# Graph attention on one Trainium2 core: values weighed between the query products, scores transposed inside the adding up, block words read a round ahead

## Chip, cores, metric

One core of a Trainium2 chip (trn2). The program is one launch of a four-layer graph network; the metric is the device time of the whole launch in microseconds, the median over runs. In what follows PE is TensorE, DVE is VectorE, ACT is ScalarE, POOL is GpSimd and SP is SyncE.

## What is computed

The network has 3125 nodes of 256 features and 50000 edges, and alternates graph layers with feed-forward layers. The change lies in the edge attention of the second graph layer, for 8 heads of 32:

```
q, k, v = projections of xn, (n, H, DH) each
ep = ef @ We + be
scores = einsum('ehd,ehd->eh', q[dst], k[src] + ep[:, None, :]) * scale
scores = scores * ew[:, None]
m = segment_max(scores, dst)
ex = exp(scores - m[dst])
s = segment_sum(ex, dst)
out = segment_sum((ex / s[dst])[:, :, None] * v[src], dst)
```

## The kernel before, in words

`attend` works on edges sorted by target, in tiles of 128 edges. 8 tiles (W) are a block, there are 49 blocks (NB), and a block's 8 tiles are handled as 4 pairs (QT), numbered q. Each engine has a program of its own, a loop of NB + 1 rounds written out; round i does the query products of block i and the softmax and sums of block i - 1. The engines meet through semaphores that count.

- POOL gathers keys and values of a block (`got`, three buffers, 8 indirect DMAs, L2230), makes one half of the one-hot matrix `pick` (L2234) when the block before has had its query products, and from block 3 on scatters two tiles of another layer's data (L636) until 64 are done. A gather waits until the block three before has been weighed.
- PE, in the order of a round: `turn_` transposes edge attributes (`T`, L2276); `expand(i, q)` multiplies `pick` by the packed queries into `qx` (L2299), four products for each of the pair's two tiles; `project_` makes the edge projection (`ep`, L2283); `turn_back` transposes exponentials, denominators and maxima of block i - 1 back (`back`, L2312); `turn_scores` transposes the scores of block i (`sT`, L2306); `add_up` multiplies the values of block i - 1 with the matrix `same` into `total` (L2321).
- The window of the queries that a tile needs is not known beforehand. Four tiles' block numbers are packed in one word of `block_of`; PE's sequencer reads it into a register (`value_load`, L2292, a TENSOR_LOAD) ahead of the pairs 0 and 2, and shifts it.
- DVE, in a round: `keys` (L2403) adds the edge projection to the keys, `stabilise` (L2409 to L2413) takes running maxima out of `sT`, `multiply(i, q)` (L2420) multiplies the keys with `qx`, `mask` (L2436) makes `same`, `denominators` (L2424) sums, `score` reduces and scales (L2428, L2431), `weigh` (L2445) multiplies the values with the weights, in four pieces, and `picks` (L2397) makes the other half of `pick`.
- ACT copies `T` out (L2354), takes the exponential (L2359), copies the weights (L2364) and, once the store of the block before has landed, the tails (L2366), and then evacuates `total` pair by pair (L2372). SP stores `out` (1088 KB a block) and loads the tables.

The waits that matter here: `expand(i, q)` waits for `multiply` two pairs back, `add_up` of pair q for the weighing of pair q and the evacuation two pairs back, `turn_scores` for the score, `turn_back` for the denominators, `expand(i + 1, 0)` for both halves of `pick`. Instructions of one engine start in the order of its program.

Of the kernel before, what the change touches and what calls it, by code (L numbers as in the profile page):

```python
# [22 lines left out]
NT = 25  # L23
# [3 lines left out]
GT = 4  # L27
# [17 lines left out]
FIELD = 32  # L45
# [2117 lines left out]
def attend(K, name, a, packed, kv, side):  # L2163
# [11 lines left out]
    NB = ET // W  # L2175
    QT = W // 2
# [3 lines left out]
    with S.ctx:  # L2180
# [35 lines left out]
        with nc.Block() as block:  # L2216
# [51 lines left out]
            def _(pe):  # L2268
# [17 lines left out]
                def expand(b, q):  # L2286
                    if q == 0:
                        pe.wait_ge(picked, b + 1)
                        pe.wait_ge(picked_far, b + 1)
                    if q % 2 == 0:  # L2290
                        g = 2 * b + q // 2
                        word.append(pe.value_load(K.block_of[0:1, g:g + 1], min_val=0, max_val=FIELD ** GT - 1))  # L2292
                    await_(pe, multiplied, QT * b + q - 1)
                    for j in range(2):
                        first = ((word[-1] >> (5 * (q % 2 * 2 + j))) & (FIELD - 1)).with_bounds(min_val=0, max_val=NT - 1)
                        at = slice((2 * q + j) * EP, (2 * q + j + 1) * EP)
                        for h in range(2):
                            for x in range(2):
                                ins = pe.matmul(qx[q % 2][:, j, :], pick[h][:, at], packed[x][:, bass.ds(first + h, 1), :].rearrange("p o n -> p (o n)"),  # L2299
                                                start=(h == 0 and x == 0), stop=(h == 1 and x == 1))  # L2300
                    ins.then_inc(qx_ready, 1)
# [10 lines left out]
                        ins = pe.transpose(back[:, k * W * HEADS:(k + 1) * W * HEADS], x[:, :], K.ident[half, half])  # L2312
                    ins.then_inc(returned, 1)

                def add_up(b):
                    pe.wait_ge(masked, b + 1)
                    for q in range(QT):
                        pe.wait_ge(weighed, QT * b + q + 1)
                        await_(pe, evacuated, QT * b + q - 1)
                        for j in range(2):  # L2320
                            ins = pe.matmul(total[q % 2][:, j, :], same[:, 2 * q + j, :], V[:, 2 * q + j, :], start=True, stop=True)  # L2321
                        ins.then_inc(summed, 1)

                word = []
                for h in range(2):
                    turn_(0, h)
                    project_(0, h)
                for i in range(NB + 1):
                    if i + 1 < NB:
                        turn_(i + 1, 0)  # L2330
                    if i < NB:
                        expand(i, 0)
                        expand(i, 1)
                    if i + 1 < NB:
                        project_(i + 1, 0)
                        turn_(i + 1, 1)
                    if i > 0:
                        turn_back(i - 1)
                    if i < NB:
                        expand(i, 2)  # L2340
                        expand(i, 3)
                    if i + 1 < NB:
                        project_(i + 1, 1)
                    if i < NB:
                        turn_scores(i)
                    if i > 0:
                        add_up(i - 1)

            @block.scalar
            def _(act):  # L2350
# [37 lines left out]
            def _(dve):  # L2388
# [47 lines left out]
                    dve.tensor_tensor(same[:, :, :], rel[b % 3][:, :].rearrange("p (j e) -> p j e", j=W),  # L2436
                                      over(K.rel_col[:, b * W:(b + 1) * W].unsqueeze(2), [EP, W, EP]), ALU.is_equal).then_inc(masked, 1)

                def weigh(b):
                    dve.wait_ge(weights_ready, b + 1)  # L2440
                    for q in range(QT):
                        await_(dve, summed, QT * (b - 1) + q + 1)
                        tiles = slice(2 * q, 2 * q + 2)
                        w = weight[:, 2 * q * HEADS:(2 * q + 2) * HEADS].rearrange("p (j h) -> p j h", h=HEADS)
# [4 lines left out]
                for i in range(NB + 1):  # L2449
# [11 lines left out]
                        denominators(i - 1)  # L2461
                    if i < NB:
                        multiply(i, 2)
                        multiply(i, 3)
                        score(i)
                    if i > 0:
                        weigh(i - 1)
                    if i + 1 < NB:
                        picks(i + 1)

# [715 lines left out]
```

## Time and profile before

| | |
|---|---|
| median of three runs | 6575.56 us (6562.96 to 6594.83) |
| the profiled execution | 6545.38 us, its span 6543.6 us |
| busy over the span | PE 4313.1 us, DVE 3755.4, POOL 3016.8, ACT 1661.8 |
| mean granted PE clock | 0.809 of full speed |
| DMA | 606.11 MB, mean 93 GB/s |

The rows below come from the profiled execution. Times in them are microseconds from the span's start, durations in microseconds too unless a row says ns. "Idle before" is time in which the engine did nothing ahead of the instruction, with what ended it; "issue" means that no semaphore explains it. Words such as `a_qx` are the tiles of the attention stage. `H` stands for one of the three gather buffers and for the weighed values, which lie in one space. Each fp32 matmul shows as two records. A granted clock of 1.00 is 2.4 GHz and 0.50 is 1.2 GHz.

### The profile page before, as it was taken

Reading aid. Unit: us, or ns where it says so; the run is one execution under the profiler, and the core shown is the slowest. Engines: PE = TensorE matmul, PEld = TensorE weight load, DVE = VectorE, ACT = ScalarE, POOL = GpSimd, SP = SyncE. Lnnn points to the kernel's source line nnn. Section 1 sums busy time; section 2 is a strip of 40 time slices with the busy share of each in tenths; the row PEclk is TensorE's granted clock in tenths of the full one; section 3 lists DMA queues with packets and bytes.
Section 4 is the critical chain, followed back from the end, with each engine's and each line's share of the span. In section 5 each row is a group of like instructions: output and inputs, shape, how many; then the busy total and the mean of one; then the engine's idle time right before and its main releaser. Section 6 shows DMA issues by size and latency. Waiting matters only on the chain. (4 is left out here: it accounts for less than half of the span.)

```text
span 6543.6 us, 78977 instructions
## 1 busy us (share of the span) xinstructions
PE 4313.1 (66%) x24756; PEld 3752.8 (57%) x24756; DVE 3755.4 (57%) x8243; ACT 1661.8 (25%) x2155; POOL 3016.8 (46%) x2769
## 2 busy tenths in 40 slices
PE   0125888887365999754888783385938787179964
PEld 0124666666245888643666662383628787177864
DVE  7864888888333444533666663640067777743344
ACT  2312333333112121101222221111216565412211
POOL 0004777777545777005777654255527473230000
PEclk9757998999676999876777776696968898598977
DMA  9204555555202222025666663003312121001200
GB/s 104 4 26 130 180 181 175 180 181 177 81 21 57 61 62 61 9 77 158 204 191 205 193 196 105 17 1 93 97 31 80 58 78 47 23 4 56 67 7 28
DMA packets 544882, 606.11 MB, mean 93 GB/s; under 512 B 257025, under 2 KB 456877, under 8 KB 543214
## 3 DMA queue, kind: packets, MB, share of 16 engines
q1 hardware_dynamic: 400793, 340.34, 19.0%
q0 software_dynamic: 143808, 262.13, 14.0%
q8 instruction: 163, 2.67, 0.2%
q14 instruction: 118, 0.97, 0.1%
HBM read 409.18 MB, written 212.53 MB: 95 GB/s over the span
## 5 line engine op out<-in xcount | busy, mean ns | idle before, releaser
L636 POOL DMA_INDIRECT dense<-copies,cell x784 | 884.7, 1128 | 578.0 <-POOLq L100 321.2
L1295 POOL DMA_INDIRECT m_got<-mB,m_at x392 | 412.0, 1051 | 138.4 <-issue 138.4
L960 POOL DMA_INDIRECT t_trec<-natural,edge x392 | 399.7, 1020 | 161.9 <-issue 119.2
L1295 POOL DMA_INDIRECT m_got<-mA,m_at x392 | 403.1, 1028 | 132.4 <-issue 121.8
L1470 PE MATMUL m_prod<-m_W,m_xT 128*128 128x256 f32 x1568 | 390.8, 392 | 0.0
L1470 PEld LDWEIGHTS m_prod<-m_W,m_xT 128*128 128x128 f32 x1568 | 281.7, 189 | 77.8 <-issue 47.4
L2230 POOL DMA_INDIRECT a_got<-aKV,idx x256 | 264.4, 1033 | 99.1 <-issue 75.3
L1812 PE MATMUL t_hp<-t_T,t_w1l 128*128 128x320 f32 x1280 | 290.6, 314 | 25.8 <-DVE t_c2b L1745 24.1
L2299 PE MATMUL a_qx<-as_packedl,a_pick 128*128 x784 | 268.2, 361 | 59.6 <-issue 58.1
L2321 PE MATMUL a_total<-H,a_same 128*128 128x256 f32 x784 | 291.2, 549 | 13.9 <-issue 12.4
L1729 DVE CAST t_hidl<-t_hid 128x640 fp32r<-128x640 f32 x160 | 84.8, 530 | 342.6 <-ACT t_hid L1860 336.5
L1460 PE MATMUL m_tp<-ident,m_xn 128*128 128x128 f32 x784 | 131.6, 323 | 219.2 <-DVE m_xn L1402 219.1
L1424 ACT ACTIVATE m_act<-m_pre 128x1024 f32<-128x1024 f32 x98 | 103.6, 1057 | 670.1 <-DVE m_pre L1362 670.1
L2321 PEld LDWEIGHTS a_total<-H,a_same 128*128 128x128 f32 x784 | 220.6, 290 | 78.9 <-issue 31.0
L1860 ACT ACTIVATE t_hid<-t_hp,t_c 128x640 f32<-128x640 f32 x160 | 127.1, 794 | 545.5 <-PE t_hp L1812 545.5
L1460 PEld LDWEIGHTS m_tp<-ident,m_xn 128*128 128x128 f32 x784 | 108.8, 168 | 248.1 <-issue 245.4
L2299 PE MATMUL a_qx<-as_packedr,a_pick 128*128 x784 | 248.6, 332 | 0.0
L2372 ACT ACTIVATE a_out<-a_total 128x512 f32<-128x512 f32 x196 | 117.0, 597 | 484.0 <-PE a_total L2321 484.0
L1837 PE MATMUL t_y<-t_w2l,t_hidl 128*125 128x256 f32 x800 | 235.7, 295 | 0.6 <-DVE t_hidr L1730 0.6
L2299 PEld LDWEIGHTS a_qx<-as_packedl,a_pick 128*128 128x128 f32 x784 | 186.5, 238 | 79.3 <-issue 72.4
L1812 PEld LDWEIGHTS t_hp<-t_T,t_w1l 128*128 128x128 f32 x1280 | 215.9, 193 | 26.0 <-issue 26.0
L1837 PE MATMUL t_y<-t_w2r,t_hidl 128*125 128x256 f32 x800 | 230.3, 288 | 0.0
(769 smaller groups left out, 14082.4 us busy)
## 6 DMA issues: line engine op xcount, KB each, us to landing
sums<-a_out SPq DMA_DIRECT2D x49, 1088.0 KB
sums<-m_out SPq DMA_DIRECT2D x98, 512.0 KB, 3.7
dense<-m_blank SPq DMA_DIRECT2D x196, 195.3 KB
s_w<-in_L_ffn_w SPq DMA_DIRECT2D x16, 1024.0 KB
g1b_count<-dense SPq DMA_DIRECT2D x75, 183.1 KB
g2b_count<-dense SPq DMA_DIRECT2D x75, 183.1 KB
rec<-t_trec POOLq DMA_DIRECT2D x28, 476.0 KB, 5.4
dense<-copies,cell POOLq DMA_INDIRECT x784, 3.3
```

The lines of the kernel that those rows point to most:

```text
L636: pool.indirect_dma_start(K.dense[k], bass.IndirectOffsetOnAxis(ap=K.cell[k][:, t:t + 1], axis=0), K.copies[:, t:t + 1], None, bounds_chec ...
L960: pool.indirect_dma_start(self.got[slot][:, j, :], None, self.K.natural, bass.IndirectOffsetOnAxis(ap=self.K.edge[:, t:t + 1], axis=0)).th ...
L1295: pool.indirect_dma_start(got[slot][m][:, j, :], None, tables[m], bass.IndirectOffsetOnAxis(ap=at[slot][:, j, c:c + 1], axis=0)).then_inc( ...
L1460: ins = pe.transpose(turnedp[:, k, j, 0:EP], xn[slot][:, j, k * 128:(k + 1) * 128], K.ident[:, :])
L1470: ins = pe.matmul(prod[:, j, :], xT[:, k, j, :], W2[:, k, :], start=False, stop=True, skip_group_check=True)
L1812: ins_ = pe.matmul(hp[f % 2][:, half, 0:HW], w, x, start=(i == 0), stop=(i == len(pairs) - 1))
L1837: ins_ = pe.matmul(y[:, t, :], x, w, start=False, stop=True, skip_group_check=True)
L1860: act.activation(hid[f % 2][:, :].rearrange("p (h w) -> p h w", h=2), hp[f % 2][:, :, 0:HW], func, bias=c1[slot][:, f:f + 1]).then_inc(h_u ...
L2230: pool.indirect_dma_start(got[b % 3][:, j, :], None, kv, bass.IndirectOffsetOnAxis(ap=K.idx[1][:, t, 0:1], axis=0)).then_inc(gathered[b % ...
L2299: ins = pe.matmul(qx[q % 2][:, j, :], pick[h][:, at], packed[x][:, bass.ds(first + h, 1), :].rearrange("p o n -> p (o n)"), start=(h == 0 ...
L2321: ins = pe.matmul(total[q % 2][:, j, :], same[:, 2 * q + j, :], V[:, 2 * q + j, :], start=True, stop=True)
L2372: act.activation(out[:, 2 * q:2 * q + 2, 0:D], total[q % 2][:, :, :], ACT.Copy).then_inc(evacuated, 1)
```

## The change

Three things move, and nothing is computed otherwise. The two word loads of a block are issued by PE's sequencer one round ahead (`load_words`). DVE weighs pairs 0 to 2 of block i - 1 between `multiply(i, 2)` and `multiply(i, 3)`, and pair 3 ahead of `score(i)`; before, all four came behind the score. PE adds up pairs 0 to 2 ahead of the words and of `turn_scores(i)`, and pair 3 behind it.

```diff
                 def expand(b, q):
...
-                    if q % 2 == 0:
-                        g = 2 * b + q // 2
-                        word.append(pe.value_load(K.block_of[0:1, g:g + 1], min_val=0, max_val=FIELD ** GT - 1))
                     await_(pe, multiplied, QT * b + q - 1)
                     for j in range(2):
-                        first = ((word[-1] >> (5 * (q % 2 * 2 + j))) & (FIELD - 1)).with_bounds(min_val=0, max_val=NT - 1)
+                        first = ((words[b][q // 2] >> (5 * (q % 2 * 2 + j))) & (FIELD - 1)).with_bounds(min_val=0, max_val=NT - 1)
...
-                def add_up(b):
+                def add_up(b, quarters):
                     pe.wait_ge(masked, b + 1)
-                    for q in range(QT):
+                    for q in quarters:
...
+                def load_words(b):
+                    words[b] = [pe.value_load(K.block_of[0:1, g:g + 1], min_val=0, max_val=FIELD ** GT - 1) for g in (2 * b, 2 * b + 1)]
+
+                load_words(0)
...
                     if i + 1 < NB:
                         project_(i + 1, 1)
+                    if i > 0:
+                        add_up(i - 1, range(0, 3))
+                    if i + 1 < NB:
+                        load_words(i + 1)
                     if i < NB:
                         turn_scores(i)
                     if i > 0:
-                        add_up(i - 1)
+                        add_up(i - 1, range(3, QT))
...
-                def weigh(b):
+                def weigh(b, quarters):
                     dve.wait_ge(weights_ready, b + 1)
-                    for q in range(QT):
+                    for q in quarters:
...
                     if i < NB:
                         multiply(i, 2)
+                    if i > 0:
+                        weigh(i - 1, range(0, 3))
+                    if i < NB:
                         multiply(i, 3)
+                    if i > 0:
+                        weigh(i - 1, range(3, QT))
+                    if i < NB:
                         score(i)
-                    if i > 0:
-                        weigh(i - 1)
```

DVE, from the denominators of a round to the picks at its end, in a middle round of the loop. Before:

```order
L2424 SCALAR_TENSOR_TENSOR a_den<-a_table,a_ex 64x128
L2420 TENSOR_TENSOR a_got<-a_got,a_qx 128x2x256 x2
L2428 TENSOR_REDUCE a_dots<-a_got 128x64
L2431 SCALAR_TENSOR_TENSOR a_scores<-a_dots,fk 128x64
L2445 TENSOR_TENSOR H<-H,a_weight 128x512 x4
L2397 TENSOR_SCALAR a_pick<-a_rel,a_column 128x1024
```

and of the changed kernel, at the same place:

```order
L2430 SCALAR_TENSOR_TENSOR a_den<-a_table,a_ex 64x128
L2426 TENSOR_TENSOR a_got<-a_got,a_qx 128x2x256
L2451 TENSOR_TENSOR H<-a_got,a_weight 128x512 x3
L2426 TENSOR_TENSOR a_got<-a_got,a_qx 128x2x256
L2451 TENSOR_TENSOR H<-a_got,a_weight 128x512
L2434 TENSOR_REDUCE a_dots<-a_got 128x64
L2437 SCALAR_TENSOR_TENSOR a_scores<-a_dots,fk 128x64
L2403 TENSOR_SCALAR a_pick<-a_rel,a_column 128x1024
```

The four weighings (`a_weight`) have moved from behind the scores to between and behind the last two multiplies.

PE, from the last projection of a round (`a_ep`) to the first transposes of the next (`a_T`). Before:

```order
L2283 MATMUL a_ep<-a_We,a_attrT 128x32 x4
L2306 MATMUL a_sT<-ident,a_scores 64x128
L2321 MATMUL a_total<-H,a_same 128x256 x8
L2276 MATMUL a_T<-ident,a_attr 64x128 x4
L2292 TENSOR_LOAD block_of
```

and of the changed kernel:

```order
L2283 MATMUL a_ep<-a_We,a_attrT 128x32 x4
L2318 MATMUL a_total<-H,a_same 128x256 x6
L2324 TENSOR_LOAD block_of
L2324 ISA x2
L2324 TENSOR_LOAD block_of
L2324 ISA x2
L2303 MATMUL a_sT<-ident,a_scores 64x128
L2318 MATMUL a_total<-H,a_same 128x256 x2
L2276 MATMUL a_T<-ident,a_attr 64x128 x4
```

The scores' transpose now has six of the eight products of the adding up, and both word loads (with the ISA rows that check and split a word), ahead of it.

PE, from `turn_back` to the first expansion behind it (the REGISTER_ALU row is its first). Before:

```order
L2312 MATMUL a_back<-ident,a_ex 128x64
L2312 MATMUL a_back<-ident,a_den 128x64
L2312 MATMUL a_back<-ident,a_most 128x64
L2292 TENSOR_LOAD block_of
L2292 ISA x2
```

and of the changed kernel:

```order
L2309 MATMUL a_back<-ident,a_ex 128x64
L2309 MATMUL a_back<-ident,a_den 128x64
L2309 MATMUL a_back<-ident,a_most 128x64
L2296 REGISTER_ALU
L2296 ISA
```

The load that stood between `turn_back` and the expansion is gone from there.

## Rows read from the trace of the kernel before

**Rows 1.** windows of the attention loop: us, busy of each engine, PEclk, DMA share, GB/s

```profile
3042.30:3701.60 659.30, 529.69 (x2568) 442.74 (x2568) 451.57 (x609) 138.64 (x303) 461.43 (x371) 0.76 0.64 197
3701.60:3973.10 271.50, 217.65 (x1040) 181.22 (x1040) 184.85 (x253) 56.30 (x124) 143.62 (x117) 0.76 0.60 186
```

**Rows 2.** waits, 3100 to 3900: total us, times, longest

```profile
DVE a_got L2420 <- PE a_qx L2299: 164.3, 84, 4.0
POOL a_pick L2234 <- PE a_qx L2299: 122.2, 41, 4.4
...
DVE H L2420 <- PE a_qx L2299: 81.9, 39, 4.0
```

**Rows 3.** timeline of TensorE, one round: start, us, instruction, idle before

```profile
3420.09 0.27 PE L2312 MATMUL a_back<-ident,a_ex 64*128 64x64 f32 x1 [0.21 <-DVE a_den L2424]
...
3421.51 0.58 PE L2299 MATMUL a_qx<-as_packedl,a_pick 128*128 x1 [1.03 <-issue]
...
3425.04 1.08 PE L2283 MATMUL a_ep<-a_We,a_attrT 64*128 64x32 f32 x8
3428.47 0.42 PE L2306 MATMUL a_sT<-ident,a_scores 128*64 128x128 f32 x1 [2.36 <-DVE a_scores L2431]
3429.13 6.58 PE L2321 MATMUL a_total<-H,a_same 128*128 128x256 f32 x16 [0.24 <-issue]
...
3435.91 0.36 PE L2299 MATMUL a_qx<-as_packedl,a_pick 128*128 x1
```

**Rows 4.** timeline of VectorE, the same round

```profile
3423.62 0.69 DVE L2420 TENSOR_TENSOR a_got<-a_got,a_qx 128x512 f32<-128x512 f32 x1 [3.59 <-PE a_qx L2299]
3425.15 0.69 DVE L2420 TENSOR_TENSOR a_got<-a_got,a_qx 128x512 f32<-128x512 f32 x1 [0.84 <-PE a_qx L2299]
3425.87 2.29 DVE L2428 TENSOR_REDUCE a_dots<-a_got 128x64 f32<-128x2048 f32 x1
...
3428.33 2.51 DVE L2445 TENSOR_TENSOR H<-a_got,a_weight 128x512 f32<-128x512 f32 x4
3430.76 0.86 DVE L2397 TENSOR_SCALAR a_pick<-a_rel,a_column 128x1024 fp32r<-128x1024 bf16 x1
...
3434.94 0.28 DVE L2413 SCALAR_TENSOR_TENSOR a_less<-a_most,a_sT 64x128 f32<-64x128 f32 x1
3437.21 0.69 DVE L2420 TENSOR_TENSOR H<-H,a_qx 128x512 f32<-128x512 f32 x1 [1.99 <-PE a_qx L2299]
...
3439.55 0.41 DVE L2424 TENSOR_TENSOR_SCAN a_den<-a_table,a_ex 64x128 f32<-64x128 f32 x1
```

**Rows 5.** sequencer's loads: TENSOR_LOAD durations at 3414.5, at 3420.1

```profile
L2292 PEldq TENSOR_LOAD <-block_of x1: 305/305/305, 3414.5 to 3414.5; - x1
...
L2292 PEldq TENSOR_LOAD <-block_of x1: 877/877/877, 3420.1 to 3420.1; - x1
```

**Rows 6.** windows around those two loads (DMA share is the last but one)

```profile
3413.65:3415.65 2.00, 2.00 (x9) 1.57 (x8) 1.90 (x5) 1.06 (x2) 1.67 (x2) 0.78 0.68 166
3419.58:3421.58 2.00, 0.76 (x7) 0.36 (x5) 0.45 (x2) 0.81 (x2) 1.39 (x3) 0.94 1.05 369
```

**Rows 7.** timeline of GpSimd, one round

```profile
3405.88 2.85 POOL L2234 TENSOR_SCALAR a_pick<-a_rel,a_column 128x1024 fp32r<-128x1024 bf16 x1 [2.40 <-PE a_qx L2299]
...
3412.00 1.09 POOL L2230 DMA_INDIRECT H<-aKV,idx  x1 [0.30 <-issue]
...
3421.48 0.95 POOL L2230 DMA_INDIRECT H<-aKV,idx  x1 [0.30 <-issue]
```

**Rows 8.** timeline of ScalarE: its copy behind the store

```profile
3423.17 0.28 ACT L2366 ACTIVATE a_out<-a_back 128x128 f32<-128x128 f32 x1 [2.43 <-DMA sums<-a_out]
```

**Rows 9.** landing of three gathers that start between 3400.0 and 3402.5

```profile
DMA to landing us min/median/max: 6.9/6.9/7.0
```

**Rows 10.** TensorE and VectorE where the clock stayed up at first

```profile
3402.37 0.38 PE L2299 MATMUL a_qx<-as_packedl,a_pick 128*128 x1 [0.98 <-issue]
...
3403.87 0.69 DVE L2420 TENSOR_TENSOR a_got<-a_got,a_qx 128x512 f32<-128x512 f32 x1 [2.93 <-PE a_qx L2299]
```

More of the change, by code:

```diff
@@ L2322, in add_up @@
                         ins.then_inc(summed, 1)
-                word = []
+                words = {}
+                def load_words(b):
+                    words[b] = [pe.value_load(K.block_of[0:1, g:g + 1], min_val=0, max_val=FIELD ** GT - 1) for g in (2 * b, 2 * b + 1)]
+                load_words(0)
                 for h in range(2):
```

## The prediction

> **What bounds the kernel now.** Only one loop of the program is touched, the attention loop of 49 rounds, so I read the windows of that loop first, then its waits, then one round on each engine, then the word loads.
>
> The windows [rows 1] lie between the score transposes of round 0 and round 48: 659.30 + 271.50 = 930.8 us for 48 rounds, 19.39 us each (659.30/34 and 271.50/14 both give 19.39). In a round TensorE is busy 747.34/48 = 15.6 us, VectorE 636.41/48 = 13.3, GpSimd at most 461.43/34 = 13.6. No engine is full, and the granted clock is 0.76, a mixture of the two levels. So a round is a circle of waits. The waits [rows 2] name it: in 41 rounds VectorE waits 164.3 + 81.9 = 246.2 us for query products (6.0 a round), and GpSimd 122.2 (3.0 a round) for the same line.
>
> One round [rows 3, 4], counted from the start of turn_back at 3420.09. The reader is to see three things. TensorE's second pair of expansions starts at 3421.51, 1.42 later, after 1.03 of idle that no semaphore explains ("issue"). VectorE then multiplies at 3423.62 and 3425.15, reduces, scores, and only then weighs (four in 2.51 us at 3428.33). TensorE sits 2.36 us until the score, transposes it at 3428.47, and only then adds up (6.58 us), so that the next expansion starts at 3435.91. Circle: products, score, transpose, adding up, products.
>
> **The 1.03 us.** It is the word load of expand(i, 2). The sequencer's TENSOR_LOAD took 0.877 us there, right behind turn_back, with nothing queued before TensorE; the one of expand(i, 0) took 0.305 while the adding up still ran, and no idle shows at 3435.91 [rows 3, 5]. The dear one stands where the DMA engines' share is 1.05, the cheap one where it is 0.68 [rows 6].
>
> **The change, step by step,** on the same round, turn_back at 0. All durations are [rows 3, 4], at that round's clock.
> 1. Word load gone from behind turn_back: second expansions start at 0.4 instead of 1.42. Multiply(2) at 0.4 + (3423.62 - 3421.51) = 2.5; products of expand(3) ready at 0.4 + 3.64 = 4.05.
> 2. VectorE puts the weighs (2.51/4, about 0.61 apart) into what were waits of 3.59 and 0.84 us: multiply(2) to 3.1, three weighs to 4.95, multiply(3) to 5.55, weigh to 6.15, reduce and score (3425.87 to 3428.33, 2.46) to 8.65. The score is not sooner (it was 3428.33 - 3420.09 = 8.24); but nothing is left behind it: picks, keys and stabilise take 3430.76 to 3435.22, 4.46, so they end at 13.1 instead of 15.1.
> 3. TensorE: expansions and projection end at 0.4 + (3426.12 - 3421.51) = 5.0. Three quarters of the adding up, 4.9 us, fill the old 2.36 us wait and end at 9.9; the score, ready at 8.65, is transposed at 9.9. That step costs 0.66 (3428.47 to 3429.13); the last quarter and the turn take 6.78 - 4.9 = 1.9, so the expansion starts at 12.4 instead of 15.8. Its first product comes 1.30 later (3435.91 to 3437.21), at 13.7.
> 4. Both word loads now stand behind the quarter's third pair, in front of the transpose. I take 1.05 us each with its checks (the dear row), 2.1 together: that part of the adding up lasts 1.65 us and its instructions are queued ahead, so up to 0.5 shows at the transpose; at the cheap row nothing does. Behind the waiting sequencer stand the transpose, the last quarter and the next expansion. I take half, 0.25.
> 5. From the first multiply to the end of the denominators 3437.21 to 3439.96, 2.75. So the next turn_back is at 13.7 + 0.25 + 2.75 = 16.7.
>
> With the clock at the upper level the second expansions give their first product 1.50 us after their start instead of 2.11 [rows 10]; then VectorE alone sets the circle: 13.1 - 0.6 + 2.75 = 15.3. So **circle A** is 15.3 to 16.7 us.
>
> **What is late next.** Two other circles come up from below.
> **Circle B**, GpSimd: from a pick to the end of the last gather before the next pick, 3405.88 to 3422.43, 16.55 us [rows 7]. The side scatters sit in it (two, 3408.73 to 3412.00, some 3.0 us) in 32 of the first 34 rounds and in none of the last 14, where B is 13.6.
> **Circle C**, landing: a pick to the last gather's start 15.6 us [rows 7]; that gather lands 7.0 later [rows 9]; keys and stabilise 3.6, multiplies to denominators 2.75, turn_back and expansions 4.2, release of the pick 0.15: together 33.3 for two rounds, 16.65 each, without scatters 15.1. Today it is hidden, since keys come some 9 us after the last gather's start. Each us of later landing adds half a us.
> The transfers of a round stay the same: 0.64 x 19.39 = 12.4 us of all engines, a share of 0.75 at 16.6 us. I let landing grow by 1 us for it: 17.15.
>
> **Sum.** 34 rounds at 17.15: 34 x 2.24 = 76 us. 14 rounds without scatters at 16.5 (circle A, nearer its slow end, since the new order still idles before turn_back): 14 x 2.89 = 40 us. Together 116. The profiled execution took 6545.4 us; so 6429. That execution lies 30 us below the median of the three runs shown, 6575.56, which is the measure of the result: 6575.6 - 116 = **6460**. Nothing outside the loop changes; the hoisted load before round 0 costs 2.1 us at most.
>
> **Rivals.**
> - *The clock stays up* (0.10). For it: the long idle is filled. Against: the shown round had 1.03 and 2.36 us of idle, and the new one still has about 1 to 1.5. Then A is 15.3 and landing stays at 7.0: 34 x 2.74 + 14 x 4.09 = 150 us, 6425. The Trainium skill ("TensorE: Matmul & The Clock Gate", A second HAM failure mode) says that small idle times between groups of matmuls make the clock go back and forth; by that rule, and the trace's 0.76 agrees, it does not stay up, and this rival falls.
> - *Contention eats half* (0.12). Gathers, the 1088 KB store and the tables now always overlap. Landing at 10 us instead of 7.0 gives circle C 18.15, and 17.8 without scatters through longer issue: 34 x 1.24 + 14 x 1.6 = 65, with TensorE at its lower level most of the time 18.5 all over: 43 us. 6510 to 6533.
> - *No gain* (0.04). Both loads hold the whole line up and their cover is gone: 2.1 at the transpose on top of A, 16.45 + 2.1 = 18.55, and 19.0 or more if also each load takes longer than 0.877. 6557 to 6575.
> - *Slower* (0.03). ScalarE copies the tails only when the store of the round before has landed, 2.43 us of idle, done 3.36 after turn_back [rows 8]. The evacuations stand behind that copy, the third pair of the adding up behind the first evacuation, and now the transpose behind the third pair; before, it stood ahead. The first sum is ready at 5.0 + 1.65 = 6.65, so there are 3.3 us of room. From there each us counts in full. To lose 0.5% (33 us, 0.7 a round) the copy must eat the gain of 116/48 = 2.4 too, and come 3.3 + 2.4 + 0.7 = 6.4 us later than now. Speaks for it: that the DMA share rises; against: nothing near such a size.
> - *My forecast* (0.71): its own range 6430 to 6505.
>
> **Numbers.** 33 us, 0.5%, is about what a measurement of this kernel can tell from no change; 6543 is the border. Faster: 0.71 + 0.10 + most of 0.12, 0.91 in all. Same: 0.06. Slower: 0.03. The range takes the clock rival's 6425 and reaches into contention at 6522.
>
> **What would show it.** In the new profile: no "issue" idle behind turn_back; rounds of 16.5 to 17.2 us, and shorter ones in the last 14; VectorE's wait for products down from 6.0 to about 3 to 4 us a round; TensorE's idle before the transpose under 1; GpSimd's wait before its pick near 0 while there are scatters; new short waits of keys for gathers. TENSOR_LOAD pairs of 2 us with idle before the transpose would show step 4 wrong; keys waiting more than 1 us a round, or 7.0 grown to 10, would show the landing term wrong; a granted clock over 0.9 would speak for the first rival. All of it is wrong if VectorE waits for the weights before its first weigh.

## The result and the profile after

| | before | after |
|---|---|---|
| median | 6569.26 us (6560.04 to 6594.83, 4 runs) | 6408.4 us (6402.98 to 6411.48, 4 runs) |
| profiled execution, its span | 6545.38, 6543.6 | 6402.98, 6401.2 |
| loop, 48 rounds | 930.8 us | 770.2 us |

The ratio is 0.9748, 95% interval 0.9719 to 0.9778: 161 us gained, where I forecast 116 and a range whose fast end was the clock rival's 6425. The direction was right and the size wrong. The loop alone gives 930.8 - 770.2 = 160.6 us. The two profiled spans differ by only 142.4, since the attention stage starts 14 to 16 us later in the profile of after (stages ahead of it vary between executions) and before's profiled execution lay 24 us under its median.

The windows of the same loop, the answer to [rows 1], with the same columns:

```profile
3057.90:3613.20 555.30, 471.61 (x2581) 393.88 (x2581) 482.64 (x613) 145.71 (x306) 452.17 (x371) 0.88 0.73 233
3613.20:3828.10 214.90, 181.74 (x1040) 151.35 (x1040) 184.80 (x252) 58.49 (x124) 152.08 (x116) 0.92 0.73 235
```

555.3/34 = 16.33 us a round with scatters and 214.9/14 = 15.35 without. Before, both kinds took 19.39, and no engine's own work was the limit. Now GpSimd's is in the rounds with scatters, as its timeline below shows; in the others VectorE is busy 184.80/14 = 13.2 us of 15.35. The granted clock has risen from 0.76 to 0.88 and 0.92. VectorE's busy time has risen as well, from 636.4 to 667.4 us, though it does the same work; that comes back below.

The waits of after, the answer to [rows 2], between 3100 and 3800:

```profile
PE a_sT L2303 <- DVE a_scores L2437: 60.2, 34, 2.3
...
DVE a_got L2426 <- PE a_qx L2296: 53.5, 31, 2.2
PE a_back L2309 <- DVE a_den L2430: 46.0, 43, 2.0
...
DVE H L2426 <- PE a_qx L2296: 29.3, 15, 2.5
...
POOL a_pick L2234 <- PE a_qx L2296: 14.5, 12, 1.7
...
DVE a_got L2409 <- DMA a_got<-aKV,idx: 1.2, 1, 1.2
...
DVE H L2409 <- DMA H<-aKV,idx: 0.5, 2, 0.3
```

VectorE's wait for query products has fallen to 53.5 + 29.3 = 82.8 us, about 2 a round (6.0 before), GpSimd's to 14.5 us in all. Keys wait for gathers 1.7 us in all of this stretch. What is left is TensorE waiting for VectorE.

One round on TensorE, the answer to [rows 3]:

```profile
3407.63 0.27 PE L2309 MATMUL a_back<-ident,a_ex 64*128 64x64 f32 x1 [0.28 <-DVE a_den L2430]
...
3407.95 0.39 PE L2296 MATMUL a_qx<-as_packedl,a_pick 128*128 x1
...
3410.69 1.07 PE L2283 MATMUL a_ep<-a_We,a_attrT 64*128 64x32 f32 x8
3411.69 3.01 PE L2318 MATMUL a_total<-H,a_same 128*128 128x256 f32 x12
3416.94 0.30 PE L2303 MATMUL a_sT<-ident,a_scores 128*64 128x128 f32 x1 [2.23 <-DVE a_scores L2437]
3417.07 1.07 PE L2318 MATMUL a_total<-H,a_same 128*128 128x256 f32 x4
...
3423.86 0.27 PE L2309 MATMUL a_back<-ident,a_ex 64*128 64x64 f32 x1 [1.49 <-DVE a_den L2430]
```

From turn_back at 3407.63 to turn_back at 3423.86 it is 16.23 us. The expansion starts 0.32 after turn_back with no idle. Three quarters of the adding up take 3.01 us, not 4.9, and the granted clock of the whole round is 1.00. They end 7.1 us after turn_back, and the score comes only at 9.3; so the old idle time before the transpose is still there, 2.23 us, only with work moved in ahead of it. Over the stretch above it is 60.2 us in some 44 rounds, 1.4 a round. Not every round is like this one: the next adding up, at 3429.21, takes 4.45 us.

The same round on VectorE, the answer to [rows 4], with the keys ahead of it:

```profile
3401.23 2.28 DVE L2409 TENSOR_TENSOR a_got<-a_got,a_ep 128x2048 f32<-128x2048 f32 x1
...
3409.35 0.69 DVE L2426 TENSOR_TENSOR a_got<-a_got,a_qx 128x512 f32<-128x512 f32 x1 [1.77 <-PE a_qx L2296]
3409.95 1.89 DVE L2451 TENSOR_TENSOR H<-H,a_weight 128x512 f32<-128x512 f32 x3
3411.76 0.68 DVE L2426 TENSOR_TENSOR a_got<-a_got,a_qx 128x512 f32<-128x512 f32 x1
3412.36 2.07 DVE L2451 TENSOR_TENSOR H<-H,a_weight 128x512 f32<-128x512 f32 x1
3414.35 2.27 DVE L2434 TENSOR_REDUCE a_dots<-a_got 128x64 f32<-128x2048 f32 x1
3416.66 0.23 DVE L2437 SCALAR_TENSOR_TENSOR a_scores<-a_dots,fk 128x64 f32<-128x64 f32 x1
```

The order is the one that the change asks for. The fourth weigh takes 2.07 us, the three ahead of it 0.6 apart. Beside it runs GpSimd's pick. Timeline of GpSimd, the answer to [rows 7]:

```profile
3395.53 0.95 POOL L2230 DMA_INDIRECT a_got<-aKV,idx  x1 [0.30 <-issue]
3396.53 2.86 POOL L2234 TENSOR_SCALAR a_pick<-a_rel,a_column 128x1024 fp32r<-128x1024 bf16 x1
...
3412.74 2.88 POOL L2234 TENSOR_SCALAR a_pick<-a_rel,a_column 128x1024 fp32r<-128x1024 bf16 x1
```

Pick to pick is 16.21 us with no wait before the pick: GpSimd is full in such a round. (Starts and ends on GpSimd are rough.) The sequencer's word loads, all of the loop, the answer to [rows 5]:

```profile
L2324 PEldq TENSOR_LOAD <-block_of x98: 296/297/497, 3032.6 to 3811.2; - x98
```

Median 0.297 us, where I had taken 1.05 each.

### The profile page after: what moved, and what is told of

Its sections match the earlier page's. It is cut to its first block and busy times, and to the rows that moved or that the text cites. A ratio compares the mean times of both kernels' runs of the same rounds, so it can differ in the third digit from the quotient of the medians.

```text
span 6401.2 us, 79024 instructions
## 1 busy us (share of the span) xinstructions
PE 4230.8 (66%) x24756; PEld 3684.5 (58%) x24756; DVE 3787.0 (59%) x8243; ACT 1669.6 (26%) x2155; POOL 3024.5 (47%) x2769
## 5 line engine op out<-in xcount | busy, mean ns | idle before, releaser
L2296 PE MATMUL a_qx<-as_packedl,a_pick 128*128 x784 | 254.5, 348 | 1.9 <-POOL a_pick L2234 1.7
L1837 PE MATMUL t_y<-t_w2l,t_hidr 128*125 128x256 f32 x800 | 231.2, 289 | 0.0
L2296 PE MATMUL a_qx<-as_packedr,a_pick 128*128 x784 | 230.4, 312 | 0.0
L2318 PE MATMUL a_total<-H,a_same 128*128 128x256 f32 x784 | 228.3, 437 | 1.6 <-issue 1.1
L936 PE MATMUL g2b_out<-g_lead,g2b_big 125*125 125x258 f32 x625 | 181.4, 290 | 47.7 <-DVE g2b_small L877 30.3
```

Of the source, the lines that this page charges most:

```text
L936: pe.matmul(out(u), big[n % SLOTS][:, at], lead[:, t, :], start=(t == 0 and gat), stop=False, skip_group_check=True)
L1837: ins_ = pe.matmul(y[:, t, :], x, w, start=False, stop=True, skip_group_check=True)
```

## The experiments

Loop lengths first, from the windows between the first and the last transpose of scores, and the ratio to the kernel before with its interval. A loop length comes from one profiled execution, a ratio from at least four; so the two can differ by some 20 us. "Round with scatters" is the mean of the first 34 rounds; in scatters_doubled only 16 of them have any, and in the two spread kernels every round from block 3 on has one or two.

| kernel | loop us | round with, without scatters | granted clock | ratio |
|---|---|---|---|---|
| before | 930.8 | 19.39, 19.39 | 0.76 | 1 |
| weighs_alone | 977.0 | 20.35, 20.37 | 0.72 | 1.0088 [1.0071, 1.0105] |
| adding_alone | 952.9 | 19.87, 19.80 | 0.75 | 1.0042 [1.0026, 1.0058] |
| words_alone | 816.7 | 16.99, 17.07 | 0.84 | 0.9848 [0.9832, 0.9865] |
| weighs_and_adding | 801.2 | 16.86, 16.29 | 0.84 | 0.9803 [0.9787, 0.9819] |
| dummy_products | 870.5 | 18.17, 18.04 | 0.85 | 0.9901 [0.9874, 0.9927] |
| store_late | 871.9 | 18.12, 18.28 | 0.84 | 0.9922 [0.9896, 0.9947] |
| after | 770.2 | 16.33, 15.35 | 0.89 | 0.9748 [0.9719, 0.9778] |
| loads_behind_first_expansions | 848.0 | 17.72, 17.53 | 0.85 | 0.9851 [0.9831, 0.9871] |
| scatters_doubled | 797.2 | 17.14, 15.33 | 0.86 | 0.9787 [0.9762, 0.9812] |
| scatters_spread | 764.9 | 15.93, 15.94 | 0.88 | 0.9743 [0.9726, 0.976] |
| mask_behind_sums | 772.0 | 16.67, 14.65 | 0.93 | 0.9757 [0.9736, 0.9778] |
| mask_behind_sums_spread | 767.8 | 15.99, 16.01 | 0.93 | 0.9763 [0.9735, 0.979] |
| both_picks | 759.8 | 15.86, 15.75 | 0.88 | 0.9737 [0.9718, 0.9755] |
| both_picks_mask | 696.7 | 14.56, 14.39 | 0.97 | 0.9633 [0.9615, 0.965] |

### The three parts, one by one

**words_alone**: the kernel before, with only the words read ahead.

```diff
                         project_(i + 1, 1)
+                        load_words(i + 1)
                     if i < NB:
                         turn_scores(i)
```

> Only the word loads move: both are read a round ahead, in front of the scores' transpose; weighing and adding up stay as before. Circle theory (the three moves act on one circle of waits): the 1.03 us of idle behind turn_back goes, the loads fall into the 2.36 us that TensorE waits for the score anyway, so a round drops from 19.39 to about 18.3 us and the launch by 50 us (ratio 0.992). Rival (the gain of the changed kernel comes from the word loads in the main): 100 us or more. Rival (the gain comes from the clock): the granted clock of the loop rises from 0.76 to over 0.85 with the idle gone.

The loop became 114 us shorter, the median 94 us, nearly double what I expected. The clock rival's sign, over 0.85, was missed by little: 0.84. Timeline of TensorE:

```profile
3443.97 1.07 PE L2283 MATMUL a_ep<-a_We,a_attrT 64*128 64x32 f32 x8
3447.40 0.30 PE L2303 MATMUL a_sT<-ident,a_scores 128*64 128x128 f32 x1 [2.35 <-DVE a_scores L2434]
3448.07 5.39 PE L2318 MATMUL a_total<-H,a_same 128*128 128x256 f32 x16 [0.37 <-issue]
```

The idle time before the transpose is still 2.35 (2.36 in [rows 3]). The idle time that went is 1.15 us a round before any expansion, 55 us in all. The rest goes with TensorE's work at a higher clock: the median of the adding up over the loop fell from 6.07 to 5.38 us.

**weighs_alone**: only VectorE's part; TensorE still adds up behind the transpose.

```diff
                         multiply(i, 2)
+                    if i > 0:
+                        weigh(i - 1, range(0, 3))
                     if i < NB:
                         multiply(i, 3)
+                    if i > 0:
+                        weigh(i - 1, range(3, QT))
+                    if i < NB:
                         score(i)
-                        weigh(i - 1)
```

> Only VectorE's order moves (three weighs between the last two multiplies, the fourth ahead of the score). Circle theory: the weighs no longer fit into the waits entirely, the score comes 1.2 to 1.4 us later, and TensorE still adds up behind it, so a round takes 20.6 us: 60 us slower (ratio 1.009). Rival (the weighs fill waits and cost nothing): within 15 us of before, or faster.

**adding_alone**: only TensorE's part; VectorE still weighs behind the score.

```diff
+                    if i > 0:
+                        add_up(i - 1, range(0, 3))
                     if i < NB:
                         turn_scores(i)
...
-                        add_up(i - 1)
+                        add_up(i - 1, range(3, QT))
```

> Only TensorE's order moves (pairs 0 to 2 added up ahead of the scores' transpose); the weighs stay behind the score, so the adding up still waits for them. Circle theory: nothing is gained, a round takes 19.4 to 19.9 us, 0 to 25 us slower (ratio 1.000 to 1.004). Rival (filling TensorE's wait is what pays): 50 us faster or more.

Timeline of TensorE:

```profile
3412.14 5.46 PE L2321 MATMUL a_total<-H,a_same 128*128 128x256 f32 x12 [3.02 <-issue]
3417.39 0.42 PE L2306 MATMUL a_sT<-ident,a_scores 128*64 128x128 f32 x1
```

The idle time has only moved from the transpose to the adding up, which waits for the weighings.

**weighs_and_adding**: both of them, words as before.

> Both moves together, the word loads left where they were. Circle theory: the two only pay together; a round is that of the changed kernel plus the 1.1 us of the load behind turn_back, partly hidden by GpSimd's circle of 16.2 us while there are scatters: 17.0 with, 16.5 without, 120 us faster than before (ratio 0.982). Rival (the three parts add): the sum of the two single results, no gain.

Each order alone makes the kernel 0.4 to 0.9% slower; together they gain 2.0%, all three within what was expected. The two moves are one change: each fills the gap that the other leaves. The words add 0.5% to that, not 1.5%. Rounds without scatters fall with them from 16.29 to 15.35 us, but those with scatters only from 16.86 to 16.33, where GpSimd is full; and only 20 of the 48 loads behind turn_back took 0.7 us or more in weighs_and_adding.

### The word loads

In weighs_and_adding the load behind turn_back is dear in some rounds and cheap in others, which shows what it depends on. Two rounds, sequencer's loads and then SyncE's queue:

```profile
L2292 PEldq TENSOR_LOAD <-block_of x1: 1025/1025/1025, 3434.4 to 3434.4; - x1
...
L2292 PEldq TENSOR_LOAD <-block_of x1: 303/303/303, 3451.4 to 3451.4; - x1
```

```profile
3430.75 0.38 SPq L2256 DMA_DIRECT2D sums<-a_out  x1
...
3446.36 0.38 SPq L2256 DMA_DIRECT2D sums<-a_out  x1
```

The dear load starts 3.6 us after the 1088 KB store was issued, the cheap one 5.0 after. Over the rounds of this kernel, loads 3.6 to 4.4 us behind a store take 0.73 to 1.25 us and those 5.0 or more behind take 0.30, but for two of 0.57 and 0.61. One more does not fit: the very last load, 3.68 us behind a store, took 0.30. In the kernel after, both loads stand late in the round, some 9 us or more behind the store's issue. The theory "store" says that a load under the store is dear; the rival says that it is the place behind turn_back or the DMA engines' share at large.

**loads_behind_first_expansions**: the kernel after, the two loads earlier in the round, under the store.

```diff
+                    if i + 1 < NB:
+                        load_words(i + 1)
                     if i + 1 < NB:
                         project_(i + 1, 0)
...
-                    if i + 1 < NB:
-                        load_words(i + 1)
                     if i < NB:
                         turn_scores(i)
```

> The changed kernel, with both word loads of the next block moved from in front of the scores' transpose to behind the first two expansions. They then run 2 to 3 us after the store of the sums was issued, while SyncE issues nothing. Store theory (a word load is slow while the 1088 KB store is being read out of SBUF, which takes some 4.5 us from its issue): the loads take 0.8 to 1.2 us each instead of 0.30. SyncE theory (they are slow while SyncE issues the table loads): 0.30 each. Either way projection, turns and turn_back stand behind them; since turn_back waits 1.1 us for the denominators, the cost is 0 to 0.7 us a round with slow loads (0 to 35 us against the changed kernel), none with fast ones.

The loads between 3100 and 3900:

```profile
L2324 PEldq TENSOR_LOAD <-block_of x90: 307/1121/1485, 3105.0 to 3885.2; - x90
```

0.99 and 1.36 us (medians of the first and the second), idle of 107.6 us before the projections (between 3100 and 3800), and 78 us lost in the loop against after. The theory stands; the price is above the 0 to 35 us that I gave, again since idle time also lowered the clock (0.89 to 0.85).

**store_late**: the kernel before; SyncE issues the store only after turn_back of the next round.

```diff
+                    if b + 1 < NB:
+                        sp.wait_ge(returned, b + 2)
```

> The kernel before, with the store of a block held back until the next turn_back is done, so that no store is in flight at the word load behind turn_back; SyncE still issues its table loads there and the gathers still run. Store theory: that load takes 0.30 us instead of 1.03, the idle behind turn_back falls from 1.15 to 0.4 us a round, and with the clock's share a round drops by 1 to 2 us: 50 to 100 us faster, ratio 0.985 to 0.992, less if the later store holds ScalarE up. SyncE theory or DMA share theory: the load stays at 0.9 to 1.1 us and the time within 15 us, or above before.

The loads, of this kernel and of the kernel before, in the same stretch:

```profile
L2294 PEldq TENSOR_LOAD <-block_of x88: 296/301/336, 3104.9 to 3894.6; - x88
```

```profile
L2292 PEldq TENSOR_LOAD <-block_of x82: 296/578/1323, 3102.9 to 3887.8; - x82
```

Not one load of this stretch is dear (0.336 at most), in the very place behind turn_back, and the kernel is 52 us faster although ScalarE now waits 282 us for stores in it. So the place was not to blame, and the store was. This run alone does not part the store from the DMA share at large, which falls around the load when the store is held back. words_alone does. A window of 2 us around its two loads at 3443.8 and 3444.5, which took 0.302 and 0.296 us and stood 6.5 and 7.2 us behind the store's issue:

```profile
3443.30:3445.30 2.00, 1.75 (x13) 1.50 (x12) 1.24 (x3) 0.00 (x0) 1.08 (x1) 1.00 1.13 358
```

The share (last but one) is 1.13, above the 1.05 of the dear load in [rows 6], and the loads are cheap. 94 of the 97 loads of that kernel that follow a store stand at a share above 0.9 (windows of 1.5 us), and none of them takes over 0.35 us. One early load of 0.5 us stood before any store, in before and in the variants; that one stays unexplained.

### TensorE's clock

**dummy_products**: the kernel before, with eight useless fp32 products into a free part of the transpose's own PSUM tile ahead of turn_scores; nothing is left out.

```diff
+                    for _ in range(8):
+                        pe.matmul(sT[:, 128:256], K.ident[:, half], K.ones[:, :], start=True, stop=True)
```

> The kernel before, with eight products of constants into unused columns of the scores' bank in front of the scores' transpose; nothing else moves. They fill 1.7 us of the 2.4 us in which TensorE waits for the score. Clock theory (idle time of TensorE costs a second time, by the lower clock in what follows): the granted clock of the loop rises from 0.76 to over 0.85, the adding up behind it takes 4 to 5 us instead of 5.1 to 6.6, and a round drops by 1 to 2 us: 50 to 100 us faster (ratio 0.985 to 0.992). Rival (idle time costs only its own length): nothing, ratio 1.000.

```profile
3404.39 1.96 PE L2345 MATMUL a_sT<-ones,ident 128*64 128x128 f32 x16
3406.72 0.30 PE L2306 MATMUL a_sT<-ident,a_scores 128*64 128x128 f32 x1 [0.37 <-DVE a_scores L2433]
3407.39 3.84 PE L2321 MATMUL a_total<-H,a_same 128*128 128x256 f32 x16 [0.37 <-issue]
```

The adding up takes 3.84 us behind them instead of 6.58, the loop's clock goes from 0.76 to 0.85, and the kernel gains 57 us from work that computes nothing. The forecast was 50 to 100 us. Idle time on TensorE is paid twice in this loop: once as itself, once as the lower level on what follows.

### What bounds the rounds now

**scatters_doubled**: the kernel after, with four side scatters a round until they are done.

```diff
-                each = -(-(last - first) // (NB - 3))
+                each = 2 * -(-(last - first) // (NB - 3))
```

> The changed kernel with four side scatters a round in 16 rounds instead of two in 32; their number stays. Theory (GpSimd's circle sets the rounds that have scatters, VectorE's the others): rounds with scatters go from 16.3 to about 19.0 us, the others stay at 15.35: 30 us slower than the changed kernel, ratio 0.980 to before. Rival (the transfers' contention or landing sets the 16.3, not GpSimd's own time): the same as the changed kernel, 0.975.

Timeline of GpSimd, two picks in a row:

```profile
3188.28 2.87 POOL L2234 TENSOR_SCALAR a_pick<-a_rel,a_column 128x1024 fp32r<-128x1024 bf16 x1
...
3207.23 2.86 POOL L2234 TENSOR_SCALAR a_pick<-a_rel,a_column 128x1024 fp32r<-128x1024 bf16 x1
```

18.95 us here, and 19.28 is the median of the 16 rounds with four scatters, as forecast (19.0): two more cost a round 3.0 us, what they take on GpSimd. Circle B sets a round with scatters. In the last 14 rounds nothing changed (15.33). The loop grew by 27 us; the ratios of this kernel and of after are not told apart by their intervals.

**scatters_spread**: the same scatters, over all the rounds from block 3 on.

```diff
-                        scatter_pairs(K, pool, side[0], min(last, first + (b - 3) * each), min(last, first + (b - 2) * each))
+                        scatter_pairs(K, pool, side[0], first + (b - 3) * (last - first) // (NB - 3), first + (b - 2) * (last - first) // (NB - 3))
```

> The changed kernel with the 64 side scatters spread evenly over 46 rounds (one or two a round) instead of two in each of 32. Theory (GpSimd's circle sets the rounds with two scatters at 16.3 us, VectorE's the others at 15.35; a round with one would need 14.9 of GpSimd): all rounds near 15.5 to 15.9, 10 to 25 us faster than the changed kernel, ratio 0.972 to 0.974. Rival (the number of scatters alone counts): no change, 0.9755.

The loop is 5 us shorter, not 10 to 25; by the ratio it is not told apart from after. All rounds are alike, as forecast, but at 15.93 us, just above the 15.5 to 15.9: GpSimd waits only 0.2 us a round ahead of its pick, and the pick itself takes 3.1 us on average here, not 2.86.

**mask_behind_sums**: the kernel after; VectorE makes `same` behind the denominators, since turn_back waits for the denominators and not for the mask.

```diff
-                    if i > 0:
-                        mask(i - 1)
...
                         denominators(i - 1)
+                        mask(i - 1)
```

> The changed kernel with VectorE's mask moved behind the denominators, into its wait for the second pair of query products (1.78 us a round). Theory (VectorE's circle sets the 14 rounds without scatters, GpSimd's the others): rounds without scatters go from 15.35 to 14.2 us, those with stay at 16.2: 15 us faster than the changed kernel, ratio 0.973. Rival (VectorE's circle sets all rounds): 1.1 us in all 48, 53 us, ratio 0.967.

Rounds without scatters fell from 15.35 to 14.65, less than the 14.2 that I expected, and rounds with them rose from 16.33 to 16.67, so that nothing was gained. Groups of VectorE between 3100 and 3600 (busy us, mean ns | idle before):

```profile
L2403 DVE TENSOR_SCALAR a_pick<-a_rel,a_column 128x1024 fp32r<-128x1024 bf16 x30 | 67.6, 2252 | 0.0
...
L2437 DVE SCALAR_TENSOR_TENSOR a_scores<-a_dots,fk 128x64 f32<-128x64 f32 x29 | 48.7, 1681 | 1.0
```

The same pick took 0.75 us and the same score 0.23 in the round of after above. One round of this kernel, VectorE and then GpSimd:

```profile
3401.15 1.75 DVE L2437 SCALAR_TENSOR_TENSOR a_scores<-a_dots,fk 128x64 f32<-128x64 f32 x1
3402.83 2.29 DVE L2403 TENSOR_SCALAR a_pick<-a_rel,a_column 128x1024 fp32r<-128x1024 bf16 x1
```

```profile
3401.69 2.88 POOL L2234 TENSOR_SCALAR a_pick<-a_rel,a_column 128x1024 fp32r<-128x1024 bf16 x1
```

Both lie beside GpSimd's pick of 2.88 us, and grew by 1.5 us each; in the round of after it was the fourth weigh, which grew by 1.4. VectorE's reduce takes 2.27 us beside it or not, and the multiplies, whose second operand lies in PSUM, stay at 0.68. The Trainium skill ("SBUF — State Buffer", Who interferes with whom) states that a VectorE instruction with two inputs in SBUF contends with a GpSimd instruction that reads SBUF, that one in a fast mode of two ports, which tensor_scalar can enter, does so as well and then one of the two engines is blocked for the whole instruction of the other, and that one with a single SBUF input outside those modes does not contend. The trace agrees on which of VectorE's instructions grow. It does not show one blocked for the whole of GpSimd's instruction: the weigh of 2.07 us ended at 3414.43, 1.2 us ahead of the end of GpSimd's pick (3415.62), and no instruction grew by more than about half of the 2.88.

It is not always VectorE that pays. GpSimd's pick takes 2.85 us in every round of before. In after its median is 2.87 between 3100 and 3600, where a weigh grows to 2.07, but in the last rounds, where no weigh takes more than some 1.0, it is GpSimd's pick that is longer (ns, min/median/max):

```profile
L2234 POOL TENSOR_SCALAR a_pick<-a_rel,a_column x13: 3182/3541/3598, 3623.6 to 3807.7; 128x1024 fp32r<-128x1024 bf16 x13
```

Nor is it VectorE's growth that holds mask_behind_sums back. GpSimd's waits in the whole loop, and a gather beside VectorE's mask:

```profile
POOL a_pick L2234 <- PE a_qx L2296: 0.7, 1, 0.7
```

```profile
3410.23 1.95 POOL L2230 DMA_INDIRECT a_got<-aKV,idx  x1 [0.30 <-issue]
```

```profile
3410.16 1.19 DVE L2442 TENSOR_TENSOR a_same<-a_rel,rel_col 128x1024 f32<-128x1024 bf16 x1
```

GpSimd waited for products once, 0.7 us, so it was full in rounds of both kinds, and its own round had grown: the 50 gathers beside the mask take 1.90 us on average, all others 0.99 (in after 1.11 and 1.00). Why they grow in the mask's new place was not tried.

**mask_behind_sums_spread**: the two edits before this one together.

> The changed kernel with the mask behind the denominators and the scatters spread evenly. Port theory (GpSimd's pick stretches VectorE's weigh, score or pick wherever they meet, up to 3 us a round): the mask's 1.1 us show in part only; rounds of 15.0 to 15.8, 20 to 45 us faster than the changed kernel, ratio 0.968 to 0.972. Rival (no such meeting matters): 14.9 in all rounds, 55 us, ratio 0.967.

A miss: 0.9763. With scatters in nearly every round, GpSimd's pick fell on VectorE's pick in nearly every round (mean 2.11 us between 3100 and 3600) and in part on the score (0.82). But GpSimd is full here too: it waits for products only 1.9 us before its picks in the whole loop, and its gathers average 1.09 us. I had expected VectorE's circle to set the rounds; GpSimd's own, longer round of 16.0 us did.

**both_picks**: the kernel after; VectorE makes both halves of `pick`, GpSimd none.

```diff
-                    pool.wait_ge(tables_in[b % 3], 16 * (W + 1) * (b // 3 + 1))
-                    await_(pool, qx_ready, QT * b)
-                    pool.tensor_scalar(pick[1][:, :], rel[b % 3][:, :], column[:, 1:2], None, ALU.is_equal).then_inc(picked_far, 1)
...
                     dve.tensor_scalar(pick[0][:, :], rel[b % 3][:, :], column[:, 0:1], None, ALU.is_equal).then_inc(picked, 1)
+                    dve.tensor_scalar(pick[1][:, :], rel[b % 3][:, :], column[:, 1:2], None, ALU.is_equal).then_inc(picked_far, 1)
```

> The changed kernel with both halves of the pick on VectorE (a second one of 0.75 us) and none on GpSimd. Port theory: the last weigh shrinks from 1.9 to 0.68 us, scores and picks stay at 0.22 and 0.75, GpSimd's circle falls to 13.4 us with scatters, and all rounds take VectorE's 15.35 + 0.75 = 16.0: the same as the changed kernel within 15 us, but with no difference between rounds with and without scatters. Rival (GpSimd's pick costs VectorE nothing): VectorE's busy time rises by 0.75 and every round to 16.1 or more, and the weighs stay at 1.0 us on average.

The weighs are back at 0.684 us each (1.01 mean in after), and rounds with and without scatters are alike: what was GpSimd's bound and the price of the meetings are both gone, for 0.75 us more on VectorE. By the ratio the kernel is not told apart from after.

**both_picks_mask**: this and the mask behind the denominators.

> As the kernel before this one, and the mask behind the denominators. Port theory: with nothing of VectorE stretched, the mask fills VectorE's wait in every round: 16.0 - 1.1 = 14.9 us in all rounds, 55 us faster than the changed kernel, ratio 0.967. Rival (landing of the gathers or the clock takes over below 16 us): 15.5 or more, with keys waiting for gathers or a granted clock under 0.85.

Its loop, then one round of VectorE, then the group of its scores:

```profile
3059.90:3756.60 696.70, 636.94 (x3621) 506.98 (x3621) 652.67 (x912) 204.34 (x430) 457.88 (x436) 0.97 0.82 257
```

```profile
3403.79 0.69 DVE L2424 TENSOR_TENSOR H<-H,a_qx 128x512 f32<-128x512 f32 x1 [0.74 <-PE a_qx L2293]
...
3406.80 0.68 DVE L2449 TENSOR_TENSOR H<-a_got,a_weight 128x512 f32<-128x512 f32 x1
```

```profile
L2435 DVE SCALAR_TENSOR_TENSOR a_scores<-a_dots,fk 128x64 f32<-128x64 f32 x35 | 7.9, 225 | 1.2
```

6326.27 us, ratio 0.9633: the best version, 236 us under before and some 75 to 82 under after. The mask move, worth nothing while GpSimd shared the pick, is worth 62 us once it does not (55 were forecast): scores take 0.225 us again, TensorE is busy 91% of the loop and its clock stands at 0.97. With GpSimd's pick two things left at once: the growth of instructions that run beside it, and 2.9 us of GpSimd's own round, which was full. No run parts the two. Since GpSimd waited for nothing in mask_behind_sums, the second is at least as good a reason for the 62 us as the first.

## Why the prediction was wrong, point by point

**Right: the mechanism.** The circle of products, score, transpose, adding up was the bound; the score did not come sooner and the denominators did (steps 1 to 3). The reader of the forecast's list finds no "issue" idle behind turn_back, VectorE's and GpSimd's waits down to 2 and 0.4 us a round, shorter rounds in the last 14, and GpSimd as the next bound where scatters are. One sign failed: TensorE's idle before the transpose was to be under 1 us, and it is 1.4 a round. In step 3 the adding up ended at 9.9, behind the score of 8.65; measured, it ended at 7.1 and the score came at 9.3, so VectorE and not TensorE set the transpose. That the two orders pay only together was not said in the forecast, but follows from its circle, and was shown.

**Wrong: two terms of the sum**, 44 us together in the loop (forecast 930.8 - 116 = 814.8, measured 770.2); the other 6 to 7 us between 6460 and 6408.4 are the base, 6575.6 taken, 6569.3 measured.

*34 rounds at 17.15, measured 16.33: 28 us.* The failed step is "I let landing grow by 1 us for it". In after, the keys of a block start 5.7 us after the start of its last gather (3395.53 to 3401.23) and do not wait, so landing took less than the 7.0 of [rows 9], not more, though the share of the DMA engines had risen to 0.73. Circle C never became the bound. Circle B did: I had read it as 16.55 us, and it measured 16.26 (median of 30 rounds, pick to pick); my round of before held a scatter of 1.43 us and a gather of 1.49, where most gathers take 0.95 to 1.0 and scatters of after 1.06 to 1.25. scatters_doubled shows B as the bound by moving it. Why landing became shorter was not tried and is open. The rows show one difference: the last gather started 5.4 us behind the 1088 KB store in the rows that gave 7.0 (store at 3397.16, gather at 3402.5), and 8.7 us behind it in after (3386.83, 3395.53). In both_picks_mask it is 4.9 us again, and landing took 6.5, 6.6 and 6.9 us in three rounds near 3300.

*14 rounds at 16.5, measured 15.35: 16 us.* The failed step is the clock: "circle A, nearer its slow end, since the new order still idles before turn_back". The long durations of step 3 came from stretches near the lower level (granted clock 0.50 in the second expansions, 0.55 in the adding up). The loop ran at 0.92 in those rounds; in the round shown above it ran at 1.00, with 3.01 us for 4.9; and 15.35 is A's fast end of 15.3. That was the rival "the clock stays up", to which I gave 0.10; its forecast for these 14 rounds was 15.3, for the others 16.65, and its sum 150 us, the nearest of all. I let the Trainium skill's rule ("TensorE: Matmul & The Clock Gate", A second HAM failure mode) speak against it, that small idle gaps make the clock go back and forth. The trace agrees with the rule in part: from transpose to transpose the granted clock of after still lies between 0.73 and 1.00. But the change removes just such gaps, so the rule speaks for the rival at least as much as against it. dummy_products and words_alone size it: 57 us for filling some 1.9 us of idle a round, 94 us for removing 1.15.

**Wrong, but small: step 4.** "1.05 us each": the two loads took 0.297. The dear row was not the DMA share of 1.05 [rows 6] at large but the 1088 KB store, which had been issued 3.65 us before; moved to the end of the round, both loads are cheap. Since 0.25 us was all that I had charged, this is 12 us at the most. It could have gone the other way: loads_behind_first_expansions shows 78 us lost in the loop by an earlier place in the same round.

**Missed: what runs beside GpSimd's pick.** The forecast puts weighs at 0.61 each wherever they stand. In rounds with scatters one of them falls beside GpSimd's pick and takes 2.07: VectorE's busy time there is 482.64/34 = 14.20 us a round, before it was 451.57/34 = 13.28. In the last 14 rounds it is 13.20, as before, and GpSimd's pick takes 3.5 us instead. Neither shows in the round by itself, since GpSimd sets the rounds in which VectorE's work grew and VectorE those in which GpSimd's did.

**A slip.** The rival "no gain" has 18.55 us a round, which gives 6575.6 - 48 x 0.84 = 6535; its 6557 belongs to 19.0.

**The range.** Its fast end was the clock rival with landing as it was, 6425. Both failed terms had their better value at once, and nothing in the range stood for that: 16.26 and 15.3 in the sum give 34 x 3.13 + 14 x 4.09 = 164 us, 6412, against 6408.4 measured.

## What to carry to other kernels

When a change fills idle time of TensorE, take the durations of its sum from rows at the upper level of the clock too, and give the case in which the clock rises a real chance: here 55 us of idle removed gave 94 us by the medians and 114 in the loop. Where two engines wait for each other in a circle, move both sides or neither, since each move alone cost 0.4 to 0.9%. Before moving work on VectorE, look at which instruction will then run beside GpSimd's own work, and count both at the durations that they have there; and see first whether GpSimd is full, since then nothing gained on VectorE shows.

## What the runs showed of the hardware

- A register load of TensorE's sequencer from SBUF takes 0.30 us. Some 1 to 4.4 us behind the issue of a 1088 KB store from SBUF it takes 0.7 to 1.5 us (medians 0.99 and 1.36 when both loads were put there), and 6.5 us behind it 0.30 again, at a DMA share of 1.13. What in the chip joins the two was not shown.
- Beside GpSimd's tensor_scalar of 2.86 us VectorE's weigh goes from 0.68 to 2.07, its score from 0.23 to 1.75 and its pick from 0.75 to 2.29 us; its reduce of 2.27 us and the multiplies with an operand in PSUM do not change. In other rounds GpSimd's instruction grows instead, to 3.5 us. What decides between the two was not tried.
- A gather's issue on GpSimd took 0.95 us, and 1.90 on average beside VectorE's mask in mask_behind_sums (1.95 in the row shown).
- With idle times of 1.0 and 2.4 us in each round the loop's granted clock was 0.76; with the first gone it was 0.84, with most of the other filled by useless products 0.85, and in both_picks_mask 0.97.
